# Moving the third stage's key and value projections, and loading masked keys by pass, in an eight-core attention kernel

## The edit

Of the eight third-stage key jobs, which stood in eight consecutive ones of the last fourteen steps of the first stage, three stay in such steps and five go to the hand-over's gaps. The thirteen values, eight of which stood in the hand-over and five among the first masked maxima, leave these places: six stand together behind the masked values' projection, four in the third stage's prologue and three ahead of its first step. The masked keys are loaded in four pieces (head group, part of four heads) instead of two, and each pass's first maximum waits for its own piece. The load of the third stage's keys for the second head group, and its constant rows, move behind the last value. The `max` jobs of passes 10 to 15 move from the end of a step to its middle where that is free. In the first stage's prologue the values are spread otherwise, and a few tail jobs of the masked stage's second half stand later in the third stage.

```diff
--- before.py
+++ after.py
@@ -268,17 +268,17 @@
         gap(one)
     slots[-1].loads += [("queries", 1), ("keys", L0, 1, 0)]
     slots[-1].hats.append(PX[1])
-    maxima(PASSES[0], [gap(values[5 + i // 2]) if i % 2 else gap() for i in range(8)])
+    maxima(PASSES[0], [gap(*some) for some in ([], values[5:6], [], [], values[6:7], [], [], values[7:8])])
     gap(smalls=[Job("max", of=PASSES[0])]).loads += [("row", 0), ("row", 1), ("late", 0, 8)]
-    soon = [gap(), gap(values[9])]
+    soon = [gap(one) for one in values[8:11]]
 
 
     steps(PASSES[0:8])
     at[0, 0].start_x = True
     at[1, 0].bounds = True
     at[2, 0].bias = True
-    for i in (0, 1, 2):
-        at[0, i].fills.append(values[10 + i])
+    for i in (0, 1):
+        at[0, i].fills.append(values[11 + i])
     at[0, 5].loads.append(("late", 8, 16))
     at[1, 1].loads.append(("late", 16, 24))
     near(0, 9).loads.append(("late", 24, 99))
@@ -296,7 +296,7 @@
         maxima(PASSES[n], [(at[n - 2 + i // steps, i % steps], SHARE[i % steps]) for i in range(LEAD, LEAD + steps)])
         at[n - 1, LEAD].smalls.append(Job("max", of=PASSES[n]))
 
-    maxima(PASSES[1], [(x, 4) for x in soon] + [(at[0, i], 5) for i in range(LEAD)])
+    maxima(PASSES[1], [(x, 3) for x in soon] + [(at[0, i], 5) for i in range(LEAD)])
     at[0, LEAD].smalls.append(Job("max", of=PASSES[1]))
     for n in range(2, 8):
         lead(n)
@@ -306,32 +306,31 @@
         near(3, t).smalls.append(Job(kind, L0, 0))
     near(3, 10).loads += [("queries", 4), ("queries", 5)]
 
-    for i, (o, chunk) in enumerate((o, chunk) for o in range(DC) for chunk in CROSS.chunks):
-        near(3, 5 + i).fills.append(Job("key", CROSS, o=o, chunk=chunk))
-
-
+    cross_keys = [Job("key", CROSS, o=o, chunk=chunk) for o in range(DC) for chunk in CROSS.chunks]
     cross_values = [Job("value", CROSS, ts=[t]) for t in range(KVT)]
+    for i in range(3):
+        near(3, 8 + 2 * i).fills.append(cross_keys[i])
     gap()
-    gap(cross_values[0], smalls=[Job("sums", unit=UNITS[3])]).loads.append(("self_ones",))
-    gap(cross_values[1], smalls=[Job("oT", L0, 1)])
-    gap(*cross_values[2:5], smalls=[Job("out", L0, 1)])
-    gap(cross_values[5], smalls=[Job("hT", L0, 1)])
-    gap(cross_values[6], smalls=[Job("k", L0, 1)])
-    gap(cross_values[7], smalls=[Job("q", L0, 1)]).loads.append(("keys", SELF, 0, 0))
-    gap(Job("v", L0, 0), Job("v", L0, 1)).loads.append(("keys", SELF, 1, 0))
-    maxima(PASSES[8], [gap(cross_values[8]), gap(cross_values[9])])
-    gap(cross_values[10], smalls=[Job("max", of=PASSES[8])])
-    maxima(PASSES[9], [gap(cross_values[11]), gap(cross_values[12])])
+    gap(cross_keys[3], smalls=[Job("sums", unit=UNITS[3])])
+    gap(cross_keys[4], smalls=[Job("oT", L0, 1)])
+    gap(*cross_keys[5:8], smalls=[Job("out", L0, 1)])
+    gap(smalls=[Job("hT", L0, 1)])
+    gap(smalls=[Job("k", L0, 1)])
+    gap(smalls=[Job("q", L0, 1)]).loads += [("keys", SELF, 0, 0), ("self_ones",)]
+    gap(Job("v", L0, 0), Job("v", L0, 1)).loads += [("keys", SELF, 0, 1), ("keys", SELF, 1, 0), ("keys", SELF, 1, 1)]
+    gap(*cross_values[0:6])
+    maxima(PASSES[8], [gap(), gap()])
+    gap(smalls=[Job("max", of=PASSES[8])])
+    maxima(PASSES[9], [gap(), gap()])
 
 
     steps(PASSES[8:16])
     at[8, 0].mids.append(Job("max", of=PASSES[9]))
 
     at[8, 1].loads.append(("queries", 6))
-    at[9, 0].loads += [("queries", 7), ("cross_ones",)]
+    at[9, 0].loads += [("queries", 7), ("cross_ones", 0)]
     for i in range(NPAR * len(CK_PARTS)):
         at[9 + (i + 1) // 2, (i + 1) % 2].loads.append(("keys", CROSS, 0, 0, [i]))
-        near(*((6, 1), (6, 2), (6, 3), (7, 1), (7, 2), (7, 3))[i]).loads.append(("keys", CROSS, 1, 0, [i]))
     for u in (4, 5, 6):
         near(u + 1, 1).mids.append(Job("sums", unit=UNITS[u]))
     near(6, 1).smalls.append(Job("oT", SELF, 0))
@@ -340,27 +339,29 @@
     near(6, 3).smalls.append(Job("q", SELF, 0))
     for n in range(10, 16):
         maxima(PASSES[n], [at[n - 2, 0], at[n - 2, 1]])
-        at[n - 1, 0].smalls.append(Job("max", of=PASSES[n]))
+        (at[n - 1, 0].smalls if at[n - 1, 0].mids else at[n - 1, 0].mids).append(Job("max", of=PASSES[n]))
     near(7, 1).loads[:0] = [("queries", 8), ("queries", 9)]
 
 
-    maxima(PASSES[16], [(near(7, 2), 4), (near(7, 3), 8)] + [(gap(), 4) for _ in range(5)])
+    maxima(PASSES[16], [(near(7, 2), 4), (near(7, 3), 8)] + [(gap(*some), 3) for some in ([], cross_values[6:7], [], cross_values[7:8], [],
+                                                                                            cross_values[8:9], cross_values[9:10])])
     near(7, 2).max_late = True
     gap(smalls=[Job("max", of=PASSES[16])])
-    soon = [gap(), gap(), gap()]
+    soon = [gap(one) for one in cross_values[10:13]] + [gap()]
+    soon[-2].loads += [("keys", CROSS, 1, 0), ("cross_ones", 1)]
 
 
     steps(PASSES[16:24])
-    maxima(PASSES[17], [(x, 4) for x in soon] + [(at[16, i], 5) for i in range(LEAD)])
+    maxima(PASSES[17], [(x, 2) for x in soon] + [(at[16, i], 5) for i in range(LEAD)])
     at[16, LEAD].smalls.append(Job("max", of=PASSES[17]))
     for n in range(18, 24):
         lead(n)
     for u in (8, 9, 10):
         near(u + 1, 1).smalls.insert(0, Job("sums", unit=UNITS[u]))
-    for t, job in ((1, Job("sums", unit=UNITS[7])), (2, Job("oT", SELF, 1)), (3, Job("out", SELF, 1)), (5, Job("hT", SELF, 1)),
-                   (6, Job("q", SELF, 1))):
+    for t, job in ((3, Job("sums", unit=UNITS[7])), (5, Job("oT", SELF, 1)), (7, Job("out", SELF, 1)), (10, Job("hT", SELF, 1)),
+                   (12, Job("q", SELF, 1))):
         near(8, t).smalls.append(job)
-    near(8, 9).loads += [("queries", 10), ("queries", 11)]
+    near(9, 1).loads += [("queries", 10), ("queries", 11)]
     near(11, 0).smalls.append(Job("oT", CROSS, 0))
     near(11, 2).smalls.append(Job("out", CROSS, 0))
     near(11, 4).smalls.append(Job("hT", CROSS, 0))
@@ -616,8 +617,10 @@
         half_keys = L0.chunks[2][0]
         key_pieces = {(st, g): [(0, st.keys)] for st in STAGES for g in range(NG)}
         key_pieces[L0, 0] = [(0, half_keys), (half_keys, KV)]
+        self_key_at = {(g, part): signal(f"keys_loaded_self{g}_heads{part}", 16 * len(K_PARTS)).next()
+                       for g in range(NG) for part in range(NPASS)}
         key_at = {(st, g, k0): signal(f"keys_loaded_{st.name}{g}_{k0}", 16 * len(K_PARTS)).next()
-                  for (st, g), some in key_pieces.items() for k0, _ in some}
+                  for (st, g), some in key_pieces.items() for k0, _ in some if st is not SELF}
 
 
         w_late = sem("weights_loaded")
@@ -632,7 +635,7 @@
         queries_scaled = {st: sem(f"queries_scaled_{st.name}") for st in (L0, CROSS)}
         neg_hi_made = signal("neg_first_part_made")
         xn_made = sem("xn_made")
-        self_ones, cross_ones = sem("ones_set_self"), sem("ones_set_cross")
+        self_ones, cross_ones = sem("ones_set_self"), [sem(f"ones_set_cross{g}") for g in range(NG)]
         y_stored = sem("y_stored")
         max_step, max_first = signal("max_negated"), signal("max_first_part")
         max_rest, max_second = signal("max_rest"), signal("max_second_part")
@@ -710,7 +713,8 @@
                         sp.dma_start(c_tok[0:L0.rows[ts[0]], ts[0], :], a["ctx"][ts[0] * P:KV, :]).then_inc(piece_loaded[i], 16)
 
                 def load_keys(st, g, piece, some=range(len(K_PARTS))):
-                    k0, k1 = key_pieces[st, g][piece]
+                    k0, k1 = key_pieces[st, g][0 if st is SELF else piece]
+                    loaded = self_key_at[g, piece] if st is SELF else key_at[st, g, k0]
                     if st is SELF:
 
                         for i in range(NXP):
@@ -732,16 +736,17 @@
                                 sp.wait_ge(*one.stored_at[part if one.alone else 0])
                         src = k_dram[st.index][part, g * GW:(g + 1) * GW, k0:k1]
                         if st is SELF:
-                            src = src.rearrange("(h d) t -> d h t", d=DH)
-                            dst = keys_self[i * DH:(i + 1) * DH, g * GH:(g + 1) * GH, k0:k1]
+                            h0 = g * GH + piece * PH
+                            src = k_dram[st.index][part, h0 * DH:(h0 + PH) * DH, :].rearrange("(h d) t -> d h t", d=DH)
+                            dst = keys_self[i * DH:(i + 1) * DH, h0:h0 + PH, :]
                         else:
                             e, r = divmod(i, len(CK_PARTS))
                             src = src.rearrange("(b e d) t -> e d b t", d=DH, e=NPAR)[e]
                             row0 = e * PW + r * DH
                             dst = keys(st)[row0:row0 + DH, g * GH // NPAR:(g + 1) * GH // NPAR, k0:k1]
-                        sp.dma_start(dst, src).then_inc(key_at[st, g, k0][0], 16)
-
-                def set_ones(which):
+                        sp.dma_start(dst, src).then_inc(loaded[0], 16)
+
+                def set_ones(which, g=0):
 
                     if which == "self_ones":
```

(18 more changed lines are left out.)

## What the kernel has to compute

```python
# x: (8, 512, 256), kv = xa = ctx: (8, 1601, 256)
xn, kvn = rmsnorm(x, gq), rmsnorm(kv, gkv)               # first stage ("L0")
attn = softmax((xn @ wq.T) . (kvn @ wk.T) * 16 ** -0.5)   # per head, 512 x 1601
x = xn + (attn . (kvn @ wv.T)) @ wo.T + bo
h = layernorm(x, attn_ln_w, attn_ln_b)                   # second stage ("self"), masked, 512 x 512
x = x + mha(h, h, q_w, q_b, k_w, v_w, v_b, o_w, o_b, mask)
h = layernorm(x, cross_ln_w, cross_ln_b)                 # third stage ("cross"), 512 x 1601
x = x + mha(h, ctx, cq_w, cq_b, ck_w, cv_w, cv_b, co_w, co_b)
h = layernorm(x, mlp_ln_w, mlp_ln_b)
x = x + gelu(h @ fc1_w.T + fc1_b) @ fc2_w.T + fc2_b
```

## The kernel as it stood

| what | value |
|---|---|
| time, median of 3 runs | 581.91 us (580.32 to 584.61) |
| the profiled execution's own time | 581.98 us |
| its span, slowest core (all cores 570.2 to 580.2) | 580.2 us |
| mean granted TensorE clock of that core | 0.903 |
| busy: PE / DVE / ACT / POOL | 513.8 / 397.0 / 368.7 / 108.8 us |
| first stage's last key job ends, about | 237.8 us |
| hand-over, to the first masked maximum | 241 to 265.8 us |
| third stage's prologue, last masked sums to first score | 367.3 to 382.7 us |

### Profiler output for the unedited kernel

How to read it: one execution, slowest core, us unless ns; L and a number is a source line. 1 busy time by engine, 2 the same in 40 slices (tenths; PEclk the granted TensorE clock), 3 DMA queues, 4 the chain that set the end, 5 groups by cost and what they waited for, 6 DMA issues and landing times. The chain is left out here.

```text
span 580.2 us, 11339 instructions; the slowest of 8 cores (570.2 to 580.2 us)
## 1 busy us (share of the span) xinstructions
PE 513.8 (89%) x4124; PEld 235.1 (41%) x4124; DVE 397.0 (68%) x959; ACT 368.7 (64%) x653; POOL 108.8 (19%) x126
## 2 busy tenths in 40 slices
PE   2788999999999999985787878799899999989898
PEld 2553334343333434462333444133333333334377
DVE  2547778989889833244989885986599988982030
ACT  2541078978879869640466758135599978977922
POOL 6200020100690010052454446000000000010010
PEclk9997589999889989997889998657699989999999
DMA  7057653306100003427012313140010000000000
GB/s 206 20 131 101 92 156 56 58 1 190 72 1 2 1 16 104 109 54 110 26 36 48 58 30 77 12 147 0 11 38 2 2 2 3 1 2 1 2 19 18
DMA packets 29962, 29.23 MB, mean 50 GB/s; under 512 B 5056, under 2 KB 26545, under 8 KB 29905
## 3 DMA queue, kind: packets, MB, share of 16 engines
q1 hardware_dynamic: 29621, 28.52, 21.9%
q10 hardware_dynamic: 288, 0.00, 0.0%
HBM read 21.71 MB, written 6.42 MB: 48 GB/s over the span
## 5 line engine op out<-in xcount | busy, mean ns | idle before, releaser
L1357 ACT ACTIVATE probs<-psum,score_scale 128x512 f32<-128x512 f32 (+1 forms) x416 | 252.5, 695 | 64.9 <-PE psum L1539 63.4
L1157 DVE TENSOR_REDUCE part_max<-psum 128x1 f32<-128x401 f32 (+1 forms) x512 | 257.1, 564 | 40.2 <-PE psum L1585 39.5
L1616 PE MATMUL psum<-probs,values_ctx 128*17 128x256 f32 (+1 forms) x1664 | 138.7, 409 | 4.1 <-ACT o_sum L1391 3.0
L1585 PE MATMUL psum<-keys_cross,queries 48*128 48x401 f16 (+1 forms) x256 | 81.8, 380 | 5.5 <-DVE part_max L1157 4.3
L1585 PE MATMUL psum<-keys_l,queries 48*128 48x401 f16 (+1 forms) x256 | 78.2, 371 | 5.5 <-DVE part_max L1157 3.2
L1539 PE MATMUL psum<-queries,keys_cross 50*128 50x256 f16 (+1 forms) x416 | 54.6, 292 | 4.6 <-ACT probs L1357 3.3
L1539 PE MATMUL psum<-queries,keys_l 50*128 50x256 f16 (+1 forms) x416 | 52.7, 285 | 0.7 <-ACT probs L1357 0.3
L1585 PEld LDWEIGHTS psum<-keys_cross,queries 48*128 48x128 f16 x256 | 22.6, 97 | 68.0 <-DVE part_max L1157 44.7
L1616 PEld LDWEIGHTS psum<-probs,values_ctx 128*17 128x17 f32 (+1 forms) x1664 | 28.6, 96 | 52.9 <-issue 46.0
L1155 DVE CUSTOM_DVE_ANT_0 junk<-psum,masks 128x512 bf16<-128x512 f32 x64 | 41.5, 681 | 10.5 <-PE psum L1589 10.2
L1585 PEld LDWEIGHTS psum<-keys_l,queries 48*128 48x128 f16 x256 | 22.1, 96 | 65.0 <-DVE part_max L1157 45.7
(11 more groups left out here) (153 smaller groups left out, 567.9 us busy)
## 6 DMA issues: line engine op xcount, KB each, us to landing
keys_cross<-k_parts_cross SPq DMA_DIRECT2D x12, 200.1 KB, 4.8
masks<-in_L_xattn_fc_w SPq DMA_DIRECT2D x2, 1024.0 KB, 6.6
keys_cross<-in_ctx_T SPq DMA_DIRECT2D x2, 800.5 KB, 7.7
probs<-in_ctx SPq DMA_DIRECT2D x3, 512.0 KB, 8.3
queries<-q_parts_self SPq DMA_DIRECT2D x24, 64.0 KB, 2.4
keys_self<-k_parts_self SPq DMA_DIRECT2D x12, 128.0 KB, 5.3
k_parts_L<-mask_parts SPq DMA_DIRECT2D x6, 200.5 KB, 5.0
k_parts_cross<-keys_self SPq DMA_DIRECT2D x6, 200.5 KB, 3.0
```

Of the source, the lines that this page charges most:

```text
L1157: op = nc.vector.tensor_reduce(dst, bank(use)[:, 0:cw], AX.X, ALU.max)
L1357: nc.scalar.activation(weights_of(c), bank(use)[0:r], ACT.Exp, scale=score_scale[0:r, SC[one.st]:SC[one.st] + 1]).then_inc(use.read[0], 1)
L1585: nc.tensor.matmul(bank(use)[:, 0:cw], queries_h[e * PW:e * PW + KP, unit.slot, b, qt * P:(qt + 1) * P], keys(st)[e * PW:e * PW + KP, unit ...
L1616: last = nc.tensor.matmul(o_ps[32 * j:32 * j + VH, part * HQ:(part + 1) * HQ], values(st)[0:r, unit.g, t, one.head(j), :], probs[0:r, of.n ...
```

## Measured

Run time went down by 2.9%.

The changed kernel is faster: the ratio of its time to that of the kernel before is 0.9709, with a 95% interval of 0.965 to 0.9768, so 2.3 to 3.5% less (on 582.5 us about 17 us). The median of its four runs, 571.64 us (566.3 to 585.7; 582.51 us for the kernel before beside it), still contains runs in which one die had a lower granted clock; the ratio leaves them out. The profiled execution took 566.74 us.

A forecast was written before the change was run, and what follows sets the result against it. First-stage steps were taken as bound by TensorE with a key chunk, ScalarE without; the masked stage by VectorE. Terms -5.1 + 0.5 - 1.5 - 0.5 + 2 = -4.6 us, from 581.9 to about 577.5 us, range 571 to 584.

The forecast's parts named there:

- Max rows in mid-step: Masked stage: max jobs moved to the middle of a step gain 0.5 us, since VectorE limits that stage.
- Five keys out of the first stage: First stage's last steps: five steps without a key chunk take 2.28 instead of 3.31 us, 5.1 us less.
- The hand-over "even": Hand-over's waits: five key chunks (about 7.8 us) replace eight values (8.2 us), so filling them costs about the same.
- 0.5 us lost to splitting on VectorE: Hand-over: VectorE must now split key chunks inside the latency chain, priced at 0.5 us lost.
- Masked prologue: Before the masked stage: six values (6.2 us) fill TensorE's 5.11 us key wait, maxima shed five values; 1.5 us gained.
- Third stage's prologue: Before the third stage: seven added values fit the slack at full clock, not at half level; 2 us charged.
- denser work bringing the clock back sooner: Third stage's prologue: the favourable case, in which the added values cost nothing; the unfavourable end was 6 us.

## Review

### Why the prediction was wrong: the direction held, the masked stage was priced at under a tenth

The forecast was 577.5 us in a range of 571 to 584, 4.6 us less than before, with its larger chance on a change of under 1%; the measured time is 2.3 to 3.5% less, 14.0 us by the cores' mean spans. Two of the moves bear nearly all of this, about half each. One is the line that puts the masked passes' max jobs into the middle of a step: undone alone in the changed kernel, the mean span rose by 6.4 us, the masked stage from 78.7 to 85.1 us and the ratio to the kernel before from 0.9709 to 0.988. The other is the place of five key jobs in the hand-over: with all eight back in the first stage and the hand-over's gaps empty, the mean span rose by 6.6 us and the ratio to 0.9874. The forecast had the second near its measured size, in part by luck; the first is the main cause of the miss.

- **Max rows in mid-step, forecast -0.5 us "since VectorE limits that stage": this step failed; the stage fell by 5.9 us.** That VectorE sets the pace was right, and just that made it a gain: part of VectorE's busy time was waiting. Two splits of the row maxima, 8 numbers per partition each, took 1.00 and 1.19 us in the median on the slowest core, against 0.17 us for the like operations between them, because they stood still until GpSimd's mask addition ended. With these additions cut to an eighth, both splits took 0.17 us and the stage 74.6 us. In mid-step the second split falls into GpSimd's pause, and a pass at the full clock takes 8.60 us instead of 9.38 us. The other part of the gain, about half, is the clock: over three passes the line saved 5.1 us in the changed kernel, 2.3 us at the full level and 2.8 us because 15 of 24 passes (three passes, eight cores) ran partly at the half level with the max job at the step's end and none with it in mid-step. Why the place calls up these stretches stays open. Put alone into the kernel before, the line took 4.6 us off the stage and 4.1 us off the mean span, but the slowest core's time did not move clear of the noise (ratio 0.997, 0.9928 to 1.0012). The Trainium skill ("SBUF — State Buffer", section "Who interferes with whom") says that VectorE and GpSimd share a pair of ports as an exclusive lock, which a VectorE cast can take and an operation with two SBUF inputs contends for, and that whoever issues first blocks the other for the whole instruction; the trace agrees, with a second split of 1.24 us that ends with a GpSimd addition of 1.26 us.
- **Five keys out of the first stage, forecast -5.1 us: the stage fell by 5.1 us, but the agreement is luck and the term was mis-sized.** With all keys back in the first stage of the changed kernel it got only 2.4 us longer. The forecast took 2.28 us for a step without a key, read from the third stage; in the first stage each key also puts an eviction of 0.60 us on ScalarE, the engine that by the forecast bounds a step without a key. Two steps with one key took 5.97 us, a step with one had taken 3.31 us in the kernel before, so 5.97 - 3.31 = 2.66 us go to a step without one, and five steps save 3.3 us. The other part of the 5.1 us was not isolated; one value job fewer in that stage's steps (1.03 us) and a mean granted clock of 0.98 instead of 0.97 lie in it.
- **The hand-over "even", with 0.5 us lost to splitting on VectorE: it fell by 1.1 us.** No delay of the chain shows. And the filling is worth more than its own work: with the five keys taken out of it the hand-over took 28.2 us instead of 24.2 us, since its granted clock fell from 1.00 to between 0.68 and 0.87. The Trainium skill ("TensorE: Matmul & The Clock Gate", section "The HAM clock gate (the "warmup" mystery)") says that recent activity sets this clock; the runs agree, 1.00 with the gaps filled and 0.68 to 0.87 with them empty.
- **Masked prologue, forecast -1.5 us: -2.3 us.** The masked keys arrive within the six values, as forecast: the 5.11 us wait ahead of the first maximum is gone.
- **Third stage's prologue, forecast +2 us with "denser work bringing the clock back sooner": +3.7 us.** The mechanism held, for values took 2.07 us in part of it, at the half level, and its mean granted clock rose from 0.59 to 0.72; the charge was too small. The stage behind it fell by 2.0 us, but that this comes from the values is not shown: three kernels without any value in that prologue took 162.1 to 163.8 us there, against 164.6 us before and 162.6 us after.
- **Not priced: -1.2 us ahead of the first score.** It goes with values spread otherwise in the first prologue: the three kernels with the new spread took 70.1 to 70.8 us there, those with the old one 71.3 to 71.6 us.

### What to carry to other kernels

Before calling a stage bound by an engine, compare the duration of each of its small operations with its like: here an operation on 8 numbers at 1.2 us, beside one at 0.17 us, was a wait in disguise, and its neighbour on another engine told what could be gained. Try placing VectorE's casts and two-input operations in GpSimd's pauses, even at the price of a short wait elsewhere (here 1.29 us of TensorE's). And work put into the waits of a latency chain can cost less than nothing: here it went with a granted clock of 1.00 for the chain's own matmuls. Read what such a move is worth pass by pass, with the clock of each pass beside it; the stage's total mixes the two.

### What was not expected of the hardware

VectorE's operations with one PSUM and one SBUF input were not held up by GpSimd: in the masked stage of the kernel before the masked maxima took 0.68 us on average whether or not they began during an addition. Operations wholly within SBUF were: there the second split took 1.22 us on average in the 40 cases on the eight cores that began during an addition, and 0.17 us in each of the 16 others; the first split took up to 1.6 us. And less work made a part slower: the hand-over without five key jobs of about 1.5 us each took 4.0 us longer than with them.
